# Centring moved from the activations to the projection weights in a one-core attention and FFN block

### What does this kernel compute?

```python
def _layernorm(x, axis=-1, eps=1e-05):
    m = jnp.mean(x, axis=axis, keepdims=True)
    v = jnp.var(x, axis=axis, keepdims=True)
    return (x - m) / jnp.sqrt(v + eps)

def kernel_func(q, k):                       # KERN_EPS = 1e-6, HD = 8
    scores = jnp.einsum('bhqd,bhkd->bhqk', q, k) / jnp.sqrt(HD)
    w = jax.nn.relu(scores)
    return w / (jnp.sum(w, axis=-1, keepdims=True) + KERN_EPS)

def attn(x, w_qkv, w_out, b_out, gamma, beta):
    qkv = (x @ w_qkv).reshape(Bx, Sx, H, 3 * HD)
    q, k, v = jnp.split(qkv, 3, axis=-1)     # then heads ahead of rows
    out = jnp.einsum('bhqk,bhkd->bhqd', kernel_func(q, k), v)
    out = out.transpose(0, 2, 1, 3).reshape(Bx, Sx, D) @ w_out + b_out
    return _layernorm(x + out) * gamma + beta

def ffn(x, theta, phi, theta_noise, phi_noise):
    real = jnp.einsum('bti,io->bto', x, jnp.cos(theta + theta_noise))
    imag = jnp.einsum('bti,io->bto', x, jnp.sin(phi + phi_noise))
    return jnp.sqrt(real * real + imag * imag)

x = x + attn(_layernorm(x), ...)
x = x + ffn(_layernorm(x), ...)
```

### What does the change do?

With C = I - 1/D (all entries), the layer norm of a row is (x C) times its rstd. The change applies C to w_qkv with one matmul, and projects raw x. K, Q and V are then those of before times the standard deviation of their row. Since ReLU keeps a positive factor, the query's factor is common to the numerator and the sum; the keys' is made good in V, whose rows are multiplied by 1/var, and whose ones column becomes 1/std (sqrt of 1/var). The guard DEN_EPS is multiplied with the standard deviation of the query, which passes through a transpose and DRAM to stand in the layout of the sums. Transposes read x_sb and wait only for the load. w_rep and w3 are copied by VectorE from PSUM and no longer by GpSimd from wqkv_sb. Warm-up matmuls of the identity go from 12 to 9. The copy of V out of PSUM (take_v) goes from one ScalarE instruction of 512 columns to one Sqrt of 64 and four scaled copies of 128. Statistics are split in two parts and placed later, and roots 0 to 3 stand late in group 0. GpSimd's fills of V for groups 1 to 3 wait for the first q_lo; its normalisation of x (xn, now for the residual alone) waits until the FFN's angles are ready, in pass 0. The step in which ScalarE takes both late halves moves from 1 to 4. New tiles and semaphores are left out of the diff.

```diff
@@ -44,10 +44,10 @@
 VW = 32
 STEPS = G * NT
 W_STEPS = 4
-WARM_UP = 12
+WARM_UP = 9
 PSUM_PAIRS = 3
 LAG = 2
-FIRST_BOTH_LATE = ((1, 11, 13, 15), (3, 8, 10, 12, 14), (0, 3, 8, 12), (3, 8, 11, 13))
+FIRST_BOTH_LATE = ((4, 11, 13, 15), (3, 8, 10, 12, 14), (0, 3, 8, 12), (3, 8, 11, 13))
 BOTH_LATE = ((3, 7, 11, 13, 15), (3, 5, 7, 9, 11, 15), (3, 7, 11, 15), (3, 7, 11, 15))
 LN_EPS = 1e-5
 DEN_EPS = 1e-6 * math.sqrt(HD)
...
@@ -389,6 +401,15 @@
 
                 for c in range(NC):
                     for g in range(G if c < NC - 1 else G - 1):
+                        if c == 0 and g == G - 1:
+                            sp.wait_ge(eps_T_ready, 1)
+                            sp.dma_start(eps_dram[:, :], eps_T[:, :]).then_inc(eps_saved, 16)
+                            sp.wait_ge(eps_saved, 16)
+                            for j in range(NC):
+                                sp.dma_start(eps_spread[:, j, :],
+                                             eps_dram[chunk(j), :].rearrange("t (u b) -> (t u) b", u=2)
+                                             .unsqueeze(0).to_broadcast([H, HD, H * CW // P])
+                                             ).then_inc(eps_loaded, 16)
                         if c < NC - 1:
                             next_queries(c, g)
                         save_values(c, g)
@@ -407,21 +428,17 @@
                 pool.wait_ge(ident_zero, 1)
                 nc.gpsimd.affine_select(out=ident[:, :], in_=ident[:, :], compare_op=ALU.not_equal, fill=1.0,
                                         base=0, pattern=[[-1, P]], channel_multiplier=1).then_inc(ident_ready, 1)
+                pool.wait_ge(ident_ready, 1)
+                pool.wait_ge(averager_ready, 1)
+                nc.gpsimd.tensor_tensor(x1T[:, 0:P], ident[:, :], averager[:, :],
+                                        ALU.subtract).then_inc(centring_ready, 1)
+
                 def pad_v(g):
 
                     heads = slice(HPG * g, HPG * (g + 1))
                     nc.gpsimd.memset(v_sb[:, :, heads, HD + 1:VW], 0.0).then_inc(v_pad, 1)
-                    nc.gpsimd.memset(v_sb[:, :, heads, HD:HD + 1], 1.0).then_inc(v_pad, 1)
 
                 pad_v(0)
-                pool.wait_ge(wqkv_loaded, 16)
-                for n in (1, 0):
-                    src = wqkv_sb[:, :].rearrange("p (h c d) -> p c h d", h=H, c=3)[:, n, 0:HPG]
-                    nc.gpsimd.tensor_copy(w_rep[:, n, :].rearrange("p (h d j) -> p h d j", h=HPG, j=4),
-                                          src.unsqueeze(3).to_broadcast([P, HPG, HD, 4])).then_inc(w_rep_ready, 1)
-                for n in range(3):
-                    src = wqkv_sb[:, :].rearrange("p (h c d) -> p c h d", h=H, c=3)[:, n]
-                    nc.gpsimd.tensor_copy(w3[:, n, :].rearrange("p (h d) -> p h d", h=H), src).then_inc(w3_ready, 1)
                 def means(c):
 
                     return mv[:, chunk(c), 0:1].to_broadcast([P, TPC, D])
@@ -430,26 +447,30 @@
                     pool.wait_ge(rstd_ready, c + 1)
                     nc.gpsimd.tensor_tensor(xn[:, chunk(c), :], x_sb[:, chunk(c), :],
                                             means(c), ALU.subtract).then_inc(centred, 1)
-                    pool.wait_ge(centred, c)
+                    pool.wait_ge(centred, c + 1)
                     nc.gpsimd.tensor_tensor(xn[:, chunk(c), :], xn[:, chunk(c), :],
                                             rstd[:, chunk(c)].unsqueeze(2).to_broadcast([P, TPC, D]),
                                             ALU.mult).then_inc(xn_ready, 1)
 
-                normalise_x(1)
-                normalise_x(2)
-                pad_v(1)
-                normalise_x(3)
-                for g in range(2, G):
+                pool.wait_ge(q_lo_ready, 1)
+                pool.wait_ge(var_ready, NC)
+                for g in range(1, G):
                     pad_v(g)
-                nc.gpsimd.memset(averager[:, :], 1 / D).then_inc(averager_ready, 1)
+                pool.wait_ge(rstd_ready, NC)
+                nc.gpsimd.tensor_tensor(eps_std[:, :], var_eps[:, :], rstd[:, :], ALU.mult).then_inc(std_ready, 1)
+                pool.wait_ge(std_ready, 1)
+                nc.gpsimd.tensor_scalar(eps_std[:, :], eps_std[:, :], DEN_EPS, None,
+                                        ALU.mult).then_inc(eps_std_ready, 1)
+                pool.wait_ge(eps_std_ready, 1)
+                pool.wait_ge(angles_ready, 1)
+                for c in range(NC):
+                    normalise_x(c)
                 nc.gpsimd.memset(o_sb[:, :, 0:(G - 1) * HPG * HD], 0.0).then_inc(o_zero, 1)
-                pool.wait_ge(xn_ready, NC - 1)
-                pool.wait_ge(xn_tile, TPC)
+                pool.wait_ge(xn_ready, NC)
                 for c in range(NC):
                     nc.gpsimd.tensor_tensor(x_sb[:, chunk(c), :], x_sb[:, chunk(c), :], means(c),
                                             ALU.subtract).then_inc(x_centred, 1)
                 pool.wait_ge(consts_loaded, 64)
-                pool.wait_ge(xT_done, NC + 1)
                 for c in range(NC):
                     if c < NC - 1:
                         nc.gpsimd.tensor_tensor(xn[:, chunk(c), :], xn[:, chunk(c), :], row(bout_b, TPC),
@@ -543,25 +564,31 @@
 
                 def take_v(c):
                     act.wait_ge(v_done, c + 1)
-                    nc.scalar.copy(v_sb[:, chunk(c), :, 0:HD],
-                                   v_bank[c].rearrange("p (t h d) -> p t h d", t=TPC, h=H)).then_inc(v_ready, 1)
+                    act.wait_ge(var_ready, c + 1)
+                    nc.scalar.activation(v_sb[:, chunk(c), :, HD],
+                                         inv_var[:, chunk(c)].unsqueeze(2).to_broadcast([P, TPC, H]), ACT.Sqrt)
+                    for t in range(TPC):
+                        n = c * TPC + t
+                        last = nc.scalar.activation(v_sb[:, n, :, 0:HD],
+                                                    v_bank[c][:, t * P:(t + 1) * P].rearrange("p (h d) -> p h d", h=H),
+                                                    ACT.Copy, scale=inv_var[:, n:n + 1])
+                    last.then_inc(v_ready, 1)
 
                 def take_head(head, bank, n, ready):
                     act.wait_ge(rep_done, n + 1)
                     nc.scalar.copy(head[:, :], bank).then_inc(ready, 1)
 
                 act.dma_start(x_sb[:, 2:TPC, :], x_v[:, 2:TPC, :]).then_inc(x_second, 16)
-                root(0)
+                act.wait_ge(ident_ready, 1)
+                nc.scalar.activation(spare_act[:, :], ident[:, 0:1], ACT.Sqrt)
                 for half in range(2):
                     act.wait_ge(xT_done, half + 1)
                     cols = slice(half * 2 * P, (half + 1) * 2 * P)
                     nc.scalar.copy(xT[:, cols], xT_bank[0][:, half, 0:2 * P]).then_inc(xT_ready, 1)
-                root(1)
+                take_xT(1)
                 take_head(k_head, sc[1][:, 0, :], 0, k_head_ready)
-                root(2)
                 take_head(q_head, pv[0][:, :], 1, q_head_ready)
                 take_v(0)
-                take_xT(1)
 
                 def relu_step(c, s):
 
@@ -634,10 +661,12 @@
                                 if at == (g, k):
                                     hook()
 
-                run_pass(0, [((0, 0), lambda: take_k(1)), ((0, 1), lambda: take_xT(2)), ((0, 2), lambda: root(3)),
+                run_pass(0, [((0, 0), lambda: take_k(1)), ((0, 1), lambda: take_xT(2)),
                              ((0, 2), lambda: take_v(1)), ((0, 3), lambda: take_k(2)), ((0, 4), lambda: take_xT(3)),
                              ((0, 5), lambda: take_k(3)), ((0, 6), lambda: take_k(0)), ((0, 7), lambda: take_q(0)),
                              ((0, 8), lambda: take_v(2)), ((0, 10), lambda: take_v(3)),
+                             ((0, 12), lambda: root(0)), ((0, 12), lambda: root(1)),
+                             ((0, 13), lambda: root(2)), ((0, 13), lambda: root(3)),
                              ((1, 8), lambda: take_q(1)), ((2, 8), lambda: take_q(2)),
                              ((3, 8), lambda: take_q(3)), ((2, 12), trig), ((3, 3), sqrt_table)])
                 for c in range(1, NC):
@@ -668,6 +697,7 @@
                 own = Own(dve, ln_own)
                 rows = Own(dve, rows_own)
 
+                nc.vector.memset(averager[:, :], 1 / D).then_inc(averager_ready, 1)
                 dve.wait_ge(ident_ready, 1)
                 nc.vector.tensor_reduce(low_rows[:, 0:1], ident[:, :].rearrange("p (a j) -> p a j", j=2)[:, :, 1],
                                         mybir.AxisListType.X, ALU.add)
@@ -681,19 +711,15 @@
                         if t == 2:
                             dve.wait_ge(x_second, 16)
                         last = nc.vector.bn_stats(stats[:, t, :], x_sb[:, t, :])
-                    own(last)
+                    last.then_inc(stats_own, 1)
+
+                def variance(c):
+                    dve.wait_ge(stats_own, c + 1)
```

(80 more changed lines are left out.)

### What does the profiler show before the change?

The page is one execution under the profiler, slowest core; times in us unless marked ns, Lnnn a source line. Parts: engine busy times, 40 slices in busy tenths (PEclk is TensorE's granted clock), DMA queues, the critical chain, the costliest instruction groups (busy, mean ns, idle before and its releaser), DMA issues.

```text
span 424.1 us, 8977 instructions
## 1 busy us (share of the span) xinstructions
PE 413.5 (97%) x3270; PEld 120.9 (29%) x3270; DVE 330.9 (78%) x652; ACT 339.3 (80%) x595; POOL 48.3 (11%) x62
## 2 busy tenths in 40 slices
PE   8899999999999999999999999999999999999995
PEld 6323222222222322222222322222222322222234
DVE  6775788777779798867788798767788798777956
ACT  2867878888788888889888888879888798888864
POOL 4793000000000100000400100000100100000111
PEclk9999999999999999999999999999999999999999
DMA  5127841001012100101011100101011000000200
GB/s 167 26 51 144 165 115 41 12 4 47 2 50 58 26 26 8 44 2 51 26 50 57 26 27 0 51 2 51 27 49 56 4 26 0 26 2 27 66 3 25
DMA packets 11133, 17.40 MB, mean 41 GB/s; under 512 B 3092, under 2 KB 4756, under 8 KB 10708
## 3 DMA queue, kind: packets, MB, share of 16 engines
q1 hardware_dynamic: 10948, 16.70, 14.6%
q10 hardware_dynamic: 144, 0.13, 0.1%
HBM read 3.86 MB, written 5.10 MB: 21 GB/s over the span
## 4 chain that ended last, share of the span: by engine, by line
PE 93%; DVE 2%; ACT 2%; DMA 1%; POOL 0%; issue 0%; DVEq 0%
PE pv L1086 60%; PE sc L1051 27%; PE pv L1141 2%; PE pv L983 1%; PE pv L992 1%; PE pv L1004 1%; PE pv L1112 1%; DMA x_sb<-x_dram 1%; ACT w_buf L573 0%; PE pv L1093 0%; DVE stats L683 0%; ACT w_buf L570 0%; PE sc L1141 0%; PE pv L972 0%; ACT L585 0%
## 5 line engine op out<-in xcount | busy, mean ns | idle before, releaser
L1086 PE MATMUL pv<-w_buf,v_sb 128*32 128x512 f32 x2048 | 272.3, 604 | 0.0
L729 DVE TENSOR_SCALAR w_buf<-sc 128x512 f32<-128x512 f32 x256 | 177.0, 691 | 73.2 <-PE sc L1051 63.3
L570 ACT ACTIVATE w_buf<-sc 128x512 f32<-128x512 f32 x256 | 153.1, 598 | 67.1 <-PE sc L1051 66.5
L573 ACT ACTIVATE w_buf<-sc 128x512 f32<-128x512 f32 (+1 forms) x256 | 183.6, 717 | 0.0
L1051 PE MATMUL sc<-q_rep,k_rep 32*128 32x512 f32 x1024 | 134.0, 494 | 2.3 <-ACT w_buf L570 0.9
L733 DVE TENSOR_SCALAR w_buf<-sc 128x512 f32<-128x512 f32 x182 | 123.9, 681 | 1.3 <-PE sc L1051 1.3
L1051 PEld LDWEIGHTS sc<-q_rep,k_rep 32*128 32x128 f32 x1024 | 52.4, 181 | 216.6 <-ACT w_buf L570 175.9
L1086 PEld LDWEIGHTS pv<-w_buf,v_sb 128*32 128x32 f32 x2048 | 40.4, 108 | 66.5 <-ACT w_buf L573 34.9
L468 POOL TENSOR_TENSOR oT<-o_raw,o_scale 128x512 f32<-128x512 f32 (+1 forms) x4 | 5.1, 1280 | 162.6 <-DMA o_scale<-inverse_dram 101.9
L484 POOL TENSOR_TENSOR mag<-sq 128x256 f32<-128x256 f32 x6 | 4.4, 731 | 77.5 <-ACT sq L608 77.5
L474 POOL TENSOR_TENSOR x<-x,mv 128x512 f32<-128x512 f32 (+1 forms) x5 | 4.3, 870 | 68.1 <-DVE x L825 55.5
(11 more groups left out here) (123 smaller groups left out, 148.0 us busy)
## 6 DMA issues: line engine op xcount, KB each, us to landing
pv_dram<-pv_sb SPq DMA_DIRECT2D x15, 256.0 KB, 2.0
q_rep<-q_hi SPq DMA_DIRECT2D x30, 64.0 KB, 2.1
q_rep<-q_lo SPq DMA_DIRECT2D x30, 64.0 KB, 2.1
k_rep<-k_hi SPq DMA_DIRECT2D x6, 256.0 KB, 4.1
k_rep<-k_lo SPq DMA_DIRECT2D x6, 256.0 KB, 5.4
x_sb<-x_dram SPq DMA_DIRECT2D x3, 256.0 KB, 3.9
o_raw<-pv_dram SPq DMA_DIRECT2D x3, 256.0 KB
o_scale<-inverse_dram SPq DMA_DIRECT2D x3, 256.0 KB
```

Of the source, the lines that this page charges most:

```text
L570: nc.scalar.activation(w_buf[:, s % W_STEPS, 0, :], early[:, 0, :], ACT.Relu).then_inc(relu[0], 1)
L573: nc.scalar.activation(w_buf[:, s % W_STEPS, 2:2 + n, :], late[:, 0:n, :], ACT.Relu).then_inc(relu[0], 1)
L729: nc.vector.tensor_scalar(w_buf[:, s % W_STEPS, 1, :], early[:, 1, :], 0.0, None, ALU.max).then_inc(relu[1], 2 if both else 1)
L1086: last = nc.tensor.matmul(bank[32 * i:32 * i + 32, :], v_sb[:, k, HPG * g + i, :], w_buf[:, s % W_STEPS, i, :], start=(k == 0), stop=(k == ...
```

### What were the times without the change?

| what | value |
| --- | --- |
| time, median of 3 runs | 426.1 us (425.95 to 426.21) |
| profiled execution | 425.92 us, its span 424.1 us |
| busy in the span | PE 413.5 us (97%), DVE 330.9 us (78%), ACT 339.3 us (80%), POOL 48.3 us (11%) |
| chain of waits, by engine | PE 93%, DVE 2%, ACT 2%, DMA 1% |
| chain of waits, first 11.4 us | x_sb lands at 4.00 us; DVE and ACT to 9.14 us; POOL normalises chunk 1 from 9.22 to 11.39 us |
| PE busy, by stretch | 2.37 of 3.00 us (10 to 13 us), 6.36 of 7.00 (13 to 20), 9.81 of 10.00 (20 to 30), 9.94 of 10.00 (30 to 40) |
| ACT busy, by stretch | 2.04 of 3.00 us (10 to 13 us), 5.85 of 7.00 (13 to 20), 6.76 of 10.00 (20 to 30), 7.01 of 10.00 (30 to 40) |
| granted TensorE clock | 0.998 over the span |

### Did it help?

The kernel needs nearly the same time, 0.37% less.

The changed kernel takes 424.37 us (median of 6 runs, 423.84 to 425.30), the kernel before 425.99 us in the same comparison (6 runs, 425.85 to 426.21). The ratio is 0.9963 with a 95% interval of 0.9953 to 0.9973: 1.6 us less, and the slowest of the changed kernel's runs is faster than the fastest of the others. The profiled execution of the changed kernel took 424.55 us, its span 422.8 us.

The account below looks back on a forecast made before the run. The prediction took TensorE to bound the kernel and summed -1.2 us up to the first value product, +0.2 us for chunk 1's copy of V and +0.1 us for the guard to -0.9 us: 425.2 us, range 424.2 to 426.6 us.

Parts of the forecast that it names:

- The direction, the bound and the place of the gain: Whole kernel: TensorE bounds it, busy 413.5 of 424.1 us; the change wins only by bringing the first value product forward.
- Start of the transposes: Before the first value product: nine warm-ups take 3.9 us instead of 5.15, so transposes start at about 5.4 us.
- VectorE before the low rows of K: Before the first value product: weight copies more, one bn_stats and bn_aggr round less; low rows at 9.9 us, 0.5 us sooner.
- The copy of chunk 2's transposes: ScalarE, before the first value product: no wait for GpSimd, step 1 relieved of its double ReLU; about 1.2 us sooner than 15.80.
- The longer copies of V: ScalarE: each 0.4 to 1.4 us longer; chunk 0's free, chunk 1's costs about 0.2 us, chunks 2 and 3 where ScalarE has room.
- The strongest way to the other side: ScalarE cannot absorb V copies of chunks 1 to 3, some 0.8 us each: 427.5 us; slower by over 0.2% had chance 0.17.
- The guard: Its added transpose was to cost 0.1 us.
- The sum: Whole kernel: about -1.2 + 0.2 + 0.1 = -0.9 us, or 425.2 us.

### Why was the prediction right, and which terms were mis-sized?

**The direction, the bound and the place of the gain: right.** The prediction said that TensorE bounds the kernel, and that the change wins what brings the first value product forward. TensorE is busy for 412.6 of 422.8 us after the change, and was for 413.5 of 424.1 us before. The first value product comes 1.54 us sooner (17.55 to 16.01 us), the tail's first matmul 1.32 us sooner, and the median falls by 1.62 us, from 425.99 to 424.37 us. The forecast was a gain of 0.9 us, to 425.2 us, with a range down to 424.2 us: the measured time lies inside it, near its lower end.

**The main cause.** The first transposes of x no longer wait for VectorE's normalisation, so the matmuls ahead of them are on the path, and three fewer warm-ups bring the transposes and all that follows forward: the first transpose starts at 5.52 us instead of 6.57 us. The gain needs the two together. With all of the change but 12 warm-ups the kernel took 425.51 us, 0.4 us below the kernel before; with 9 warm-ups and nothing else of the change it took 426.89 us, about 1 us above it; with both it took 424.37 us. So by the medians 1.1 of the 1.6 us come with the three warm-ups. Runs of the changed kernel fall into two groups, a longer one with a mean granted clock of 1.000 and a shorter one with 0.998 or 0.999, and within a group the warm-ups are worth 0.6 to 0.9 us. What is left belongs to the rest of the change; no kernel was timed that separates its pieces, but in the profiles the way from the first transpose to the first value product is 0.49 us shorter (10.98 to 10.49 us). In the kernel before, the first transpose waits for a tile that VectorE starts to normalise at 6.17 us (6.26 in the run with 9 warm-ups), so the shorter warm-up only made TensorE idle, for 1.03 us.

**Start of the transposes: right.** The prediction had them start at 5.4 us, after 3.9 us of warm-ups; the trace shows 5.52 us, after 4.00 us. The first projection was put at 7.5 us and started at 7.42 us: the centring matmul and the transposes of chunk 1, which now stand ahead of it, give back 0.34 us.

**VectorE before the low rows of K: mis-sized.** This is the term that made the forecast gain too small. The low rows of K are the low parts that VectorE computes before the first scores. The prediction had VectorE reach them at 9.9 us, 0.5 us sooner than before. It reached them at 9.32 us, 1.10 us sooner. The weight copies from PSUM took 0.87 us (6.98 to 7.85 us), bn_stats the 0.78 us after that, and bn_aggr with the two small operations 0.69 us (8.63 to 9.32 us): 2.34 us from 6.98 us on. Before the change VectorE had 4.25 us to do from 6.17 us on, the normalisation of chunk 0 (1.03 us) and two rounds of statistics of 1.61 us each. The prediction names one round less and the copies more, but not the normalisation that goes as well. What was gained there reaches the first scores, 1.22 us sooner.

**The copy of chunk 2's transposes: mis-sized, and partly without effect.** It was to start 1.2 us sooner, which the sum took over whole for the first value product, and starts 1.92 us sooner (15.80 to 13.88 us). By then another wait ends last: TensorE waits 0.66 us for VectorE's ReLU before the second half of step 2's scores, so that the next V projection starts 1.54 us sooner (16.46 to 14.92 us). The double ReLU of ScalarE, which the prediction counted in, hardly matters: put back alone to step 1, it makes the copy start 0.4 us later, but from the first projection to the first value product it took 8.66 us, against 8.59 us with it moved, and the kernel took 424.60 us. So the forecast was 0.5 us up to the low rows and 0.7 us after them; it was 1.10 us up to them and 0.44 us after them, and the two errors in part cancel in the sum. That much of its closeness is luck.

**The longer copies of V: right.** They were put at 0.4 to 1.4 us more each, free for chunk 0 and 0.2 us for chunk 1. ScalarE is held 1.16 us instead of some 0.6 us, so 0.6 us more. Set against the kernel with one plain copy, chunk 0's cost 0.01 us and chunk 1's 0.11 us, and that kernel took 424.12 us in all; it runs up to there 0.13 us ahead for a reason of its own, which is taken off here. By the Trainium skill (ScalarE: Activation LUTs, "What ACT_TABLE_LOAD costs") an ACTIVATE takes 186 ns and 0.833 ns for each column, a pointer operand adds 93 ns, and neighbours overlap by as much; an estimate from that page is 0.29 us for each scaled copy of 128 columns. The trace shows somewhat less: four of them, start to start, fill the 1.00 us from 10.46 to 11.46 us, or 0.25 us each. One plain copy of all 512 columns takes 0.59 us, so the price is that of four instructions and a root in place of one, and not that of their columns.

**The strongest way to the other side** was that ScalarE could not absorb these copies, at 0.8 us a chunk and 427.5 us in all. It did not happen: TensorE idles 0.25 us between 20 and 30 us and not at all between 30 and 40 us, where ScalarE is busy for 9.09 of 10 us; before the change it idled 0.19 and 0.06 us there.

**The guard.** 0.1 us was forecast for its transpose and 0.11 us measured.

**The sum.** Forecast were -1.2 us at the first value product, +0.2 and +0.1 us after it: -0.9 us, or 425.2 us. The profile shows -1.54, +0.11 and +0.11 us, which makes -1.32 us; the two profiled executions differ by 1.37 us (425.92 and 424.55 us). The median differs by 1.62 us, since the changed kernel's time varies more from run to run (below), and the profiled execution was a little above its median.

### What carries over to other kernels?

Here the warm-up matmuls were free as long as what followed waited for another engine anyway; with that wait gone, three of them cost 0.6 to 1.1 us. So when the first real work is made to depend on the load alone, shorten the warm-up in the same change, and not before it: without the rest of the change the idle stretch that came in their place cost 1 us in the median and up to 2.3 us. Whether fewer than 9 would win more here was not tested. For work that other engines get ahead of the first matmul, add the rows of that one engine between its two waits, start to start, and see which wait ends last at each landmark.

### What did the runs show of the hardware that was not expected?

The granted clock fell after two short idle stretches. With 9 warm-ups in the kernel before, TensorE was busy from 1.52 to 5.63 us, idled 1.03 us, transposed for 1.09 us and idled 0.46 us; its granted clock was then 0.66 between 8.5 and 9.5 us and 0.50, which is 1.2 GHz, between 9.5 and 11 us, while the engine worked without a pause. The two projections there took 3.03 us (8.22 to 11.25 us) instead of 1.82 us. With 12 warm-ups, and TensorE busy through to the transposes, the clock stayed at 1.00 (2.4 GHz) there. Not every execution paid for it: five of 12 runs were as fast as with 12 warm-ups. The four slowest, of 427.9 to 428.2 us, have a mean granted clock of 1.000 against 0.996 in the profiled run of 427.0 us, so their loss is not explained by a fall that the records show. The Trainium skill (TensorE: Matmul & The Clock Gate, "What's actually happening") says that a gate lets pass a part of the clock's pulses by how busy the engine has been recently, half of them after idling; the trace agrees with that.

The first matmuls ran at half pace although their records show a granted clock of 1.00. In the changed kernel the first transpose starts 4.00 us after the first warm-up, 0.22 us for each of the 18 passes of 128 columns. With the double ReLU put back, the same 18 took 3.72 us (1.52 to 5.24), and the four transposes after them 0.44 us, 0.11 us each (5.24 to 5.68); in the profile of the change itself these took 0.61 us, and in the changed kernel with 12 warm-ups 0.72 us. So the moment at which the pace rises differs from one execution to the next. The same section of this page of the Trainium skill says that the moment of the rise varies from run to run, and these three profiles agree. Before the change 29 runs spread over 425.78 to 426.51 us, and six runs of the changed kernel spread over 423.84 to 425.30 us. It fits that the wait for VectorE hid the start of the pace before and nothing hides it now; that the wider spread comes from there is argued from three profiles, not shown. What the times do show is two groups: with the double ReLU put back, five runs with a mean granted clock of 1.000 took 424.91 to 425.40 us and five with 0.999 took 423.88 to 424.30 us, and with 12 warm-ups in the changed kernel they took 425.85 to 425.99 and 424.54 to 425.51 us. The higher mean clock goes with the longer time; why is open. A kernel that differs by less than 1 us from another is therefore better compared within such a group.
